# Sums of states by accumulating transposes, the rounding constant subtracted by ScalarE, a low-half test of the weights and written instruction order, in a two-stream audio tower on 8 cores

## The edit

1. *Sums.* In place of two fp32 products with the identity, 128 x 500 each, a `SUM` makes eight transposes (128 x 125 to 125 x 128) that accumulate in PSUM. The sum comes out already transposed, so the step `Y` is gone. D*u is made by ScalarE (`UD`, four 128 x 250 operations for a stream) and accumulated by four more transposes at the end of each half; VectorE adds the bank to the residual.
2. *Constant.* TensorE transposes the rounded values with the constant still in them, in fp32, and ScalarE subtracts it while copying out of PSUM to bf16. VectorE's two subtracting steps are gone; the copy for the down projection is four 128 x 500 operations in place of two 128 x 1000.
3. *Test.* The lookup weights are cast to bf16 (not fp16), and ScalarE sums the absolute values of the lower 16 bits of the fp32 words. GpSimd's subtractions are gone. The activations stay fp16.
4. *Order.* The scheduler and its tables are gone; the order of each engine is written out. When stream 1's scan ends, TensorE's list has stream 0's `KV` ahead of stream 1's `A_t`, and VectorE's list has stream 0's `X1` ahead of stream 1's `YQ`, `A_la` and `A_l`.

```diff
-def plan(steps):
...
-        start, u = max(((t, v) for t, v in starts if t <= first + WINDOW_US and v[1] == chosen[1]), key=lambda s: way[s[1]])
...
+ORDER = {
...
+    PE: """
...
+        Qp.0.0.0 Qp.0.0.1 WF C.1.12 Dn.0.0 C.1.13 Qp.0.1.0 Qp.0.1.1 C.1.14 Dn.0.1 LOOKUP SUM.1.12 SUM.1.13 C.1.15 SUM.1.14 SUM.1.15 X_t.0.0 X_t.0.1 KV.0.0
+        KV.0.1 A_t.1.0 Qt.0.0 GU.1.0.0 GU.1.0.1 GU.1.0.2 Qt.0.1 A1.0 A_t.1.1 GU.1.0.3 GU.1.1.0 GU.1.1.1 GU.1.1.2 O.0.0 Qp.1.0.0 GU.1.1.3 Qp.1.0.1 O.0.1 Dn.1.0
...
+    DVE: """
...
+        WF Gl.0.1 SC.1.25 SC.1.26 SC.1.27 SC.1.28 Dn.0.0 SC.1.29 SC.1.30 Dn.0.1 X1a.0 LOOKUP SC.1.31 SC.1.32 X1.0 YQ.1.1 A_la.1 A_l.1 KV.0.0 KV.0.1 KP.0.0
+        GU.1.0.0 GU.1.0.1 KP.0.1 A1.0 GU.1.0.2 Qv.0.0 Qv.0.1 GU.1.0.3 GU.1.1.0 GU.1.1.1 Gl.1.0 GU.1.1.2 GU.1.1.3 Gl.1.1 O.0.0 O.0.1 X2a.0 X2.0 Dn.1.0 Dn.1.1
...
-                for step, engine in steps:
-                    if engine == name and step[0] in emit:
-                        emit[step[0]](*step[1:])
+                for kind, *which in steps:
+                    emit[kind](*which)
...
-                for k in range(2):
-                    last = mm(bank[YBANK][:, 0:2 * SEQ], ident[:, :], sx_pairs[slot // 2][:, :, k, :],
-                              start=i % GROUPS + k == 0, stop=i % GROUPS == GROUPS - 1 and k == 1)
+                last_of_half = i % GROUPS == GROUPS - 1
+                for cc in range(2):
+                    for k in range(2):
+                        for j in range(NT):
+                            col0 = (NT * j + cc) * P
+                            last = mm(bank[YBANK][0:TK, col0:col0 + P], sx[slot + cc][:, k * SEQ + j * TK:k * SEQ + (j + 1) * TK], ident[:, :],
+                                      is_transpose=True, start=i % GROUPS + cc + k + j == 0, stop=False)
+                if last_of_half:
+                    pe.wait_ge(ud_act[b], KC * (b + 1))
+                    for cc in range(2):
+                        for j in range(NT):
+                            col0 = (NT * j + cc) * P
+                            last = mm(bank[YBANK][0:TK, col0:col0 + P], u[b][:, 2 * (i // GROUPS) + cc, j * TK:(j + 1) * TK], ident[:, :],
+                                      is_transpose=True, start=False, stop=cc + j == 2)
                 last.then_inc(sum_ps, 1)
-
-            def transpose_y(b, j):
-                if j == 0:
-                    pe.wait_ge(y_dve[b], KC)
-                n = OWN[b][j]
-                claim(n)
-                for k in range(KC):
-                    last = tr(bank[n][0:TK, k * P:(k + 1) * P], u[b][:, k, j * TK:(j + 1) * TK], ident[:, :])
-                last.then_inc(yt_ps[b], 1)
...
-                    last = tr(bankb[n][:, k * P:k * P + TK], zq[b][:, j, k * P:(k + 1) * P], identb[0:TK, 0:TK])
+                    last = tr(bank[n][:, k * TK:(k + 1) * TK], zX[b][:, j, k * P:(k + 1) * P], ident[0:TK, 0:TK])
...
-            def transpose_pq(b, j):
-                for half in range(2):
-                    take(pq_dve[b])
-                    n = OWN[b][half]
-                    claim(n, (pt_act[b], 2 * j + half + 1))
-                    for k in range(FC // 2):
-                        f = FC // 2 * half + k
-                        last = tr(bankb[n][:, k * P:k * P + TK], pq[b][:, f * P:(f + 1) * P], identb[0:TK, 0:TK])
+            def transpose_p(b, j, half):
+
+                pe.wait_ge(q_act[b], 2 * j + half + 1)
+                for g in range(2):
+                    n = OWN[b][g]
+                    claim(n, (pt_act[b], 4 * j + 2 * half + g + 1))
+                    for k in range(KC):
+                        f = FC // 2 * half + KC * g + k
+                        last = tr(bank[n][:, k * TK:(k + 1) * TK], pbuf[b][j][:, f * P:(f + 1) * P], ident[0:TK, 0:TK])
                     last.then_inc(pt_ps[b], 1)
...
+            def scale_u(b):
+
+                act.wait_ge(dtu_dve[b], b + 1)
+                act.wait_ge(pb_ps[b], b + 1)
+                for c in range(KC):
+                    A(u[b][:, c, :], u[b][:, c, :], ACT.Copy, scale=dcol[:, c:c + 1]).then_inc(ud_act[b], 1)
...
-                src = bankb[OWN[b][2 + j]][:, 0:KC * P].rearrange("p (k n) -> p k n", k=KC)[:, :, 0:TK]
-                A(xq[b][:, :, j * TK:(j + 1) * TK], src, ACT.Copy).then_inc(xq_act[b], 1)
+                src = bank[OWN[b][2 + j]][:, 0:KC * TK].rearrange("p (k n) -> p k n", k=KC)
+                A(xq[b][:, :, j * TK:(j + 1) * TK], src, ACT.Identity, bias=magic[:, 1:2]).then_inc(xq_act[b], 1)
...
+                for g in range(2):
+                    done = 4 * j + 2 * half + g + 1
+                    act.wait_ge(pt_ps[b], done)
+                    src = bank[OWN[b][g]][:, 0:KC * TK].rearrange("p (k n) -> p k n", k=KC)
+                    f = FC // 2 * half + KC * g
+                    A(pT[b][:, f:f + KC, 0:TK], src, ACT.Identity, bias=magic[:, 1:2]).then_inc(pt_act[b], 1)
...
-            def sum_rest(m, i):
+            def sum_low_halves(m, i):
...
-                act.wait_ge(rest_pool, 2 * (piece + 1))
-                A(stage[:, i % 2, :], stage[:, i % 2, :], ACT.Abs, accum_out=inexact[:, piece:piece + 1]).then_inc(inexact_act, 1)
+                act.wait_ge(w16_act, piece + 1)
+                low = stage[:, i % 2, :].bitcast(i16).rearrange("p (n two) -> p n two", two=2)[:, :, 0]
+                A(low, low, ACT.Abs, accum_out=inexact[:, piece:piece + 1]).then_inc(inexact_act, 1)
...
-            def skip(b, q):
+            def add_y(b, q):
 
                 dve.wait_ge(sum_ps, (b * STEPS + HALF * (q + 1)) // 2)
-                for cc in range(2):
-                    c = 2 * q + cc
-                    V.scalar_tensor_tensor(u[b][:, c, :], u[b][:, c, :], dcol[:, c:c + 1], bank[YBANK][:, cc * SEQ:(cc + 1) * SEQ], ALU.mult, ALU.add)\
-                        .then_inc(y_dve[b], 1)
-
-            def add_y(b, j):
-                take(yt_ps[b])
-                then(V.tensor_tensor(hB[b][:, j, :], bank[OWN[b][j]][0:TK, :], hB[b][:, j, :], ALU.add))
-                dve.sem_inc(bank_free[OWN[b][j]], 1)
-                link(V.bn_stats(st[b][:, j, :], hB[b][:, j, :]))
+                part = hB[b][:, :, q * 2 * P:(q + 1) * 2 * P]
+                V.tensor_tensor(part, bank[YBANK][0:TK, :].rearrange("p (j n) -> p j n", j=NT), part, ALU.add).then_inc(y_dve[b], 1)
+                if q == 1:
+                    dve.wait_ge(y_dve[b], 2)
+                    for j in range(NT):
+                        link(V.bn_stats(st[b][:, j, :], hB[b][:, j, :]))
...
-                marks = [link(V.tensor_scalar(zX[b][:, j, :], zX[b][:, j, :], cB[b][:, 1, j:j + 1], MAGIC, ALU.mult, ALU.add)) for j in range(NT)]
                 for j in range(NT):
-                    after(marks[j])
-                    V.tensor_scalar(zq[b][:, j, :], zX[b][:, j, :], MAGIC, None, ALU.subtract).then_inc(zq_dve[b], 1)
+                    V.tensor_scalar(zX[b][:, j, :], zX[b][:, j, :], cB[b][:, 1, j:j + 1], MAGIC, ALU.mult, ALU.add).then_inc(zq_dve[b], 1)
 
...
-            def quantised(b, j):
-                if j > 0:
-
-                    dve.wait_ge(pt_ps[b], 2 * j)
-                for half in range(2):
-                    take(q_act[b])
-                    V.tensor_scalar(pq[b][:, half * 1024:(half + 1) * 1024], pbuf[b][j][:, half * 1024:(half + 1) * 1024], MAGIC, None, ALU.subtract)\
-                        .then_inc(pq_dve[b], 1)
-
...
-            def weight_rest(m, i, half):
-
-                piece = PIECES * (m - 3) + i
-                pool.wait_ge(w16_act, piece + 1)
-                part = slice(half * PIECE // 2, (half + 1) * PIECE // 2)
-                copy = (w1_16 if m == 3 else w2_16[:, :, :]).rearrange("p a n -> p (a n)")[:, i * PIECE:(i + 1) * PIECE]
-                G.tensor_tensor(stage[:, i % 2, part], stage[:, i % 2, part], copy[:, part], ALU.subtract).then_inc(rest_pool, 1)
```

More of the change, by code:

```diff
@@ L13 @@
 SP, PE, ACT, DVE, POOL = "sync", "tensor", "scalar", "vector", "gpsimd"
-AFTER, BESIDE = "after", "beside"
 OWN = (range(0, 4), range(4, 8))
@@ L198 @@
-ONE_BY_ONE = ("WC", "WP", "WK", "T_s", "T_n", "T_v", "T_e", "T_h", "F_z", "F_p", "F_b", "F_d", "F_e", "F_f",
-              "A_t", "GU", "Qb", "X_t", "KV", "A1", "Qv", "O", "Y")
-SIGNAL_US, WINDOW_US = 0.2, 0.3
-def plan(steps):
-    table = step_table(steps)
-    followers = {u: [] for u in table}
-    for u, (_, _, before, _) in table.items():
-        for v in before:
-            followers[v].append(u)
-    way = {}
-    pend = {u: len(f) for u, f in followers.items()}
-    ends = [u for u in table if not pend[u]]
-    while ends:
-        u = ends.pop()
-        way[u] = table[u][0] + SIGNAL_US + max([way[f] for f in followers[u] if u in table[f][1]], default=0)
-        for v in table[u][2]:
-            pend[v] -= 1
-            if not pend[v]:
-                ends.append(v)
-    for u in way:
-        way[u] += URGENT.get(u[0][:2], 0)
-    pend = {u: len(table[u][2]) for u in table}
```

(112 more changed lines are left out.)

192 lines of the change are left out of this document (18 added, 174 removed), and 5 rows, old and new, of the table STAGES.

## The program it belongs to

```python
# x: (16, 750, 512); D = 512, FF = 2048, 16 states
h = tok(x)                              # softmax attention over channels: q, k, v are 250 rows each
h = h + mamba(layernorm(h))             # x_t = exp(A*dt)*x_{t-1} + dt*B*u ; y = sum_n C*x + D*u
h = h + bitffn(layernorm(h))            # ternary weights, activations rounded to 8 bits
h = h + attn(layernorm(h))              # Y = A[:, None, :] * Q ; Y @ W_out + b_out + X
h = h + lookup_ffn(layernorm(h))        # gelu(round(h@W1 / 0.1) * 0.1) @ W2, W = t * 2**-e

# activation_quant
scale = 127.0 / jnp.clip(jnp.max(jnp.abs(x), axis=-1, keepdims=True), 1e-05, None)
return jnp.clip(jnp.round(x * scale), -128, 127) / scale
```

## Where the time went without the edit

| | |
|---|---|
| time, median of 3 | 435.13 us (434.83 to 435.26) |
| profiled execution | 435.49 us, span 433.3 us (cores: 425.8 to 433.3 us) |
| TensorE busy | 321.8 us (74%) |
| VectorE busy | 298.6 us (69%) |
| ScalarE busy | 231.9 us (54%) |
| GpSimd busy | 206.9 us (48%), of it the weight subtractions of line 1467: 18.1 + 17.6 us |
| granted TensorE clock, mean | 0.873 of full speed |

### Profiler output for the unedited kernel

How to read it: one execution, slowest core, us unless ns; L and a number is a source line. 1 busy time by engine, 2 the same in 40 slices (tenths; PEclk the granted TensorE clock), 3 DMA queues, 4 the chain that set the end, 5 groups by cost and what they waited for, 6 DMA issues and landing times. The chain is left out here.

```text
span 433.3 us, 4242 instructions; the slowest of 8 cores (425.8 to 433.3 us)
## 1 busy us (share of the span) xinstructions
PE 321.8 (74%) x1304; PEld 183.4 (42%) x1304; DVE 298.6 (69%) x446; ACT 231.9 (54%) x382; POOL 206.9 (48%) x310
## 2 busy tenths in 40 slices
PE   1769573696597656096686494499999899989994
PEld 0344242342253132053242243265585368657772
DVE  1563769999899989999899975967664433343112
ACT  0567579689269678076487566266450233324330
POOL 1001105976564097928488756635742554234330
PEclk9959695799689959679898877889999999999998
DMA  7976502025055200002202225300000000000003
GB/s 184 347 186 200 188 3 97 0 95 197 2 196 192 98 0 2 0 0 98 97 2 97 98 98 194 95 2 0 0 2 0 2 1 2 0 1 2 2 1 100
DMA packets 6662, 31.12 MB, mean 72 GB/s; under 512 B 876, under 2 KB 1376, under 8 KB 3818
## 3 DMA queue, kind: packets, MB, share of 16 engines
q1 hardware_dynamic: 6634, 30.79, 22.0%
HBM read 29.76 MB, written 1.02 MB: 71 GB/s over the span
## 5 line engine op out<-in xcount | busy, mean ns | idle before, releaser
L675 PE MATMUL bank<-bc,pick 96*128 96x250 bf16 x96 | 21.0, 310 | 46.7 <-DVE sbuf L1155 34.4
L706 PE MATMUL bank<-sbuf,ident 128*128 128x500 f32 x96 | 55.3, 708 | 0.0
L1388 POOL TENSOR_TENSOR sbuf<-sbuf 128x500 f32<-128x500 f32 x24 | 33.7, 1428 | 37.6 <-DVE sbuf L1146 24.5
L1388 POOL TENSOR_TENSOR sbuf<-s1buf,sbuf 128x500 f32<-128x500 f32 x24 | 31.0, 1320 | 34.3 <-DVE s1buf L1146 17.5
L1162 DVE TENSOR_TENSOR_SCAN sbuf<-bank,sbuf 128x500 f32<-128x500 f32 x32 | 37.8, 1185 | 0.5 <-DVE tbuf L1211 0.4
L675 PEld LDWEIGHTS bank<-bc,pick 96*128 96x128 bf16 x96 | 7.7, 106 | 69.7 <-DVE sbuf L1155 44.9
L1396 POOL TENSOR_SCALAR rB<-mv 125x2 f32<-125x2 f32 x10 | 3.2, 320 | 61.2 <-DVE mv L1095 60.8
L1155 DVE TENSOR_TENSOR sbuf<-sbuf,bank 128x500 f32<-128x500 f32 x48 | 31.0, 646 | 1.7 <-PE bank L675 1.7
L706 PEld LDWEIGHTS bank<-sbuf,ident 128*128 128x128 f32 x96 | 20.2, 232 | 15.6 <-issue 15.0
L706 PE MATMUL bank<-wout,ident 128*128 128x500 f32 x32 | 19.4, 739 | 7.6 <-DVE wout L1155 7.6
L1162 DVE TENSOR_TENSOR_SCAN sbuf<-wout,sbuf 128x500 f32<-128x500 f32 x16 | 23.8, 1490 | 0.4 <-DVE tbuf L1211 0.2
(11 more groups left out here) (269 smaller groups left out, 869.2 us busy)
## 6 DMA issues: line engine op xcount, KB each, us to landing
stage<-w_t SPq DMA_DIRECT2D x8, 1024.0 KB, 4.8
stage<-gate_t SPq DMA_DIRECT2D x4, 1024.0 KB, 14.2
stage<-up_t SPq DMA_DIRECT2D x4, 1024.0 KB, 7.2
stage<-down_t SPq DMA_DIRECT2D x4, 1024.0 KB, 4.8
win<-w_in SPq DMA_DIRECT2D x1, 3072.0 KB, 12.0
wout<-w_out SPq DMA_DIRECT2D x1, 1024.0 KB, 5.0
tbuf<-x SPq DMA_DIRECT2D x1, 896.0 KB
win<-x SPq DMA_DIRECT2D x1, 896.0 KB
```

The lines of the kernel that those rows point to most:

```text
L675: last = mm(bank[n][:, k * SEQ:(k + 1) * SEQ], one_hot, bc[b][:, :], start=True, stop=True)
L706: last = mm(bank[YBANK][:, 0:2 * SEQ], ident[:, :], sx_pairs[slot // 2][:, :, k, :], start=i % GROUPS + k == 0, stop=i % GROUPS == GROUPS ...
L1388: G.tensor_tensor(sx[step % SLOTS].rearrange("p (s n) -> p s n", s=2), dtu[b][:, c, :].unsqueeze(1).to_broadcast([P, 2, SEQ]), bb[:, 2 * g ...
```

## Forecast, written ahead of the run

The prediction took VectorE to bound the scans and TensorE the stage after stream 1's scan. From 435 us it took 13, 10, 6 and 2 us and added 2 for the tail: 406 us, range 394 to 421.

## On the chip

Change in run time: -8.3%.

The kernel after the change takes 398.94 us (median of 4, 397.92 to 399.61), where the kernel before takes 435.19 us: a ratio of 0.9166, 95% interval 0.9146 to 0.9187. The forecast was 406 us, with a range of 394 to 421.

A forecast was written before the change was run, and what follows sets the result against it.

The forecast's parts named there:

- Scans end earlier: Both streams' scans, limited by VectorE: with work taken off it, stream 1's scan should end about 13 us earlier.
- VectorE's own work that is removed: Inside the scans: stream 0's four conversions, 6.2 us, and smaller subtractions with D*u steps, an estimated 4 us more.
- operations that GpSimd stretched: VectorE operations lengthened beside GpSimd's 35.7 us of weight subtractions: an estimated 3 us back once those are gone.
- The row that the forecast quoted for the conversions: Profile row for stream 0's four conversions on VectorE inside the scans, taken as 6.2 us of removable work.
- The gap: After stream 1's scan, TensorE partly idle: stream 0's KV products fill it, worth up to 11.2 us, counted as 10.
- the later gaps: Waits while norms are computed, about 8 us each in the chain: partly filled by the other stream, 6 us.
- TensorE's sums: SUM steps on TensorE: transposes halve them, but mostly off the path, worth 2 us.
- Transposes and copies behind the quantisation: On the tail: fp32 transposes and finer copies cost about 2 us.
- The other side: Tail's first 60 us at half TensorE speed after lighter scans: about 30 us lost, ending at 438; chance of slower 0.04.

## Afterwards

### Why the prediction was right, and which of its terms were off

The time lay inside the range, and 406 us was 7 us above what was measured. The mechanisms were named (less work on VectorE, operations stretched beside GpSimd, a gap that stream 0's products fill), but their sizes were not right. That the sum came so close is in part luck: it gave too much to the gaps, and it left out what the new order does before the gap.

**Main cause.** Two things carry the 36.2 us. GpSimd's sixteen weight subtractions held up VectorE, which sets the time of the scans: with them removed and nothing else but the kind of test, in the scheduler's old order, the kernel took 417.59 us, 17.4 us less. The written order brings 20.7 us on top of all the removed work: with all of it removed in the old order the kernel took 419.63 us, with the written order 398.94. Taking the constant off VectorE and summing by transposes brought 5.7 and 5.2 us, each alone; put on top of the test in the old order, the two together made the kernel 2.0 us slower than the test alone.

**Scans end earlier: 13 us forecast, 18.3 measured on the slowest cores, 16.2 by the medians over the cores.** The forecast gave 10 us to VectorE's own work that is removed and 3 us to operations that GpSimd stretched. It was the other way round. From their first step to their last product with C the scans took 181.1 us before, 170.7 us with the test alone and 166.8 us with all three parts in the old order (medians over the cores): 10.4 us for the stretch and 3.9 us for the rest. With the test alone the rounding falls from 2324 to 481 ns (two of them) and four conversions from 1588 to 679 ns in the mean, 7.3 us together, in the scans. Behind the scans, in the chain that the end waits for, the normalising falls from 2382 to 544 ns (two of them) and an operation on 125 x 2 elements from 1961 to 209 ns, 5.4 us together. VectorE's busy time as a whole fell by 15.1 us in that run, so the stretch is most of its 17.4 us. The row that the forecast quoted for the conversions, 6.2 us, was itself a stretched one, so the same time was counted as VectorE's work. In the kernel after the scans take 170.0 us; the rest of their earlier end is an earlier start.

**Start of the scans: not in the sum, 8.1 us measured on the slowest cores, 6.0 by the medians over the cores.** The forecast read the order only behind the scans. Ahead of them VectorE of the kernel before waits 2.74 us for a load and rounds three weight pieces in front of the step sizes (start us, us, instruction):

```profile
44.16 2.29 DVE L1322 TENSOR_REDUCE wsum<-stage 128x1 f32<-128x2048 f32 x1 [2.74 <-DMA stage<-up_t]
...
62.74 3.68 DVE L1332 TENSOR_SCALAR stage<-stage,wscale 128x2048 f32<-128x2048 f32 x3
66.33 0.67 DVE L1139 TENSOR_SCALAR sbuf<-sbuf 128x1000 f32<-128x1000 f32 x1
...
73.20 2.27 DVE L1162 TENSOR_TENSOR_SCAN sbuf<-bank,sbuf 128x500 f32<-128x500 f32 x2
```

In the kernel after one pair of pieces goes ahead and the softplus step (line 987) is put between it and the next:

```profile
55.20 2.48 DVE L1165 TENSOR_SCALAR stage<-stage,wscale 128x2048 f32<-128x2048 f32 x2
57.60 0.67 DVE L987 TENSOR_SCALAR sbuf<-sbuf 128x1000 f32<-128x1000 f32 x1
...
65.09 2.47 DVE L1010 TENSOR_TENSOR_SCAN sbuf<-bank,sbuf 128x500 f32<-128x500 f32 x2 [1.97 <-ACT bank L799]
```

The first scan step starts at 65.09 us, not at 73.20. With all three parts in the old order it started at 72.9 us on the slowest core, and at 70.5 us by the median over the cores, against 70.2 us before and 64.2 us after. So the earlier start is the order's doing.

**The gap: 10 us forecast, and 6 us for the later gaps; 5.9 us measured for the tail's arrangement as a whole.** With the kernel after, but stream 1's quantisation and its gate and up products put back ahead of stream 0's KV products, the ratio to the kernel before was 0.9301, against 0.9166. That run was made on a second chip, where the kernel before was 4.4 us slower; the times as measured differ by 10.2 us, so 5.9 us holds only if that chip slows both kernels alike. Either figure is under the 16 us of the sum. With the old tail TensorE worked 0.24 us in 10 at the place of the gap, and in the kernel after 18.51 of 20 us, so the mechanism is right: KV fills it. The gain is smaller than the gap. The rest of the order's 20.7 us, 14.7 by the same ratios, comes before the end of the scans: the earlier start, the weight tests, the last of which starts at 210.8 us, and stream 0's quantised network, which TensorE has finished by then. These three were not tried one by one. A later gap stays open in the kernel after, where the chain passes through a norm on GpSimd at 304 to 308 us; how the rest of the difference arises was not measured.

**TensorE's sums: 2 us forecast on the path.** The sums' products fell from 74.7 us (55.3 + 19.4) to 46.0 us (33.4 + 12.6) of busy time. With the sums alone the granted clock at 150 to 175 us fell from 0.80 to 0.57, and the kernel took 429.83 us, 5.2 us less. That is inside the 429 to 432 us that had been estimated for VectorE's steps and the way through the transposes behind the scan without any gain from TensorE, so no run shows a gain from its halved sums.

**Transposes and copies behind the quantisation: 2 us forecast as a cost.** With the constant taken off VectorE alone, the time behind the scans rose by 1.4 us (178.5 to 179.9, medians over the cores), which fits.

**The other side: a low clock in the tail, 438 us.** Half of it came. In the scans the granted clock did fall, to 0.60 at 150 to 175 us against 0.80 in the kernel before. But it did not last into the tail: in the kernel after TensorE is granted 0.90 at 240 to 260 us, while it runs the KV products, and 1.00 from 260 to 380 us.

**Open.** With all three parts in the old order 12.5 us of the single gains are missing. Of these 3.6 us are conversions counted twice. By the medians over the cores about half is missing already when the scans end: the test, the constant and the sums alone moved that end forward by 10.4, 7.1 and 2.3 us, all three together by 13.4 us. Why the scans gain no more was not found. The other half is missing behind the scans. There the last weight test on ScalarE starts at 263.6 us with all three parts and at 264.7 us with the test alone, though the scans end 3.0 us earlier; that the tests hold the rest back is likely but not shown. The run that moved them ahead shortened the time from scan to KV by 7.1 us, but lost it to a wait for a load, so it does not settle it.

### What to carry to other kernels

Before a term is read from the busy time of an engine, look at whether the same form takes a shorter time elsewhere in the trace: 2324 ns here against 484 ns there, with the same shape, is time lost to another engine that no list of waits shows: with that engine's work removed the form took 481 ns. Single gains from the removal of work need not add up in a fixed order: here 12.5 of 28.3 us were missing, about half of them behind the scans, where the next stage starts hardly earlier than with the largest part alone. So look at when the next stage starts, not only at what became shorter. A new order is read from its beginning: 6 to 8 us of this one were gained before the first of the scans.

### What was not expected of the hardware

ScalarE's sum of absolute values takes longer over 2048 16-bit halves, every second one, than over 2048 fp32 words: 1899 ns a piece before and, after,

```profile
L911 ACT ACTIVATE stage<-stage x8: 2466/2495/2512, 137.6 to 210.8; 128x2048 int16<-128x2048 int16 x8
```

so the test adds 0.6 us a piece to ScalarE while it takes 4.5 us (two of 2.25 us) off GpSimd. And TensorE's granted clock fell with the accumulating transposes alone in place of the products with the identity, from 0.80 to 0.66 at 100 to 125 us and from 0.80 to 0.57 at 150 to 175 us. No run here shows what of the transposes lowers it.
